# A decoder's first norm applied on ScalarE, with its transposes between the projections, and the mix for a gate made per group

### What is the reference?

```python
def _layernorm(x, axis=-1, eps=1e-05):
    m = jnp.mean(x, axis=axis, keepdims=True)
    v = jnp.var(x, axis=axis, keepdims=True)
    return (x - m) / jnp.sqrt(v + eps)

x = _layernorm(x + _L0_attn_ref(x, Wqkv, Wout))      # segments of 512, dilated keys; ends in out @ Wout.T
x = _layernorm(x + _L0_xattn_ref(x, ctx_1024))       # softmax(x @ ctx.T / 16) @ ctx
x = _layernorm(x + _L0_ffn_ref(x, ...))
# _L0_ffn_ref:
x_prev = jnp.concatenate([jnp.zeros((B, 1, C), x.dtype), x[:, :-1, :]], axis=1)
xr = mu_r * x + (1.0 - mu_r) * x_prev                # the mix for the gate
xk = mu_k * x + (1.0 - mu_k) * x_prev                # the mix for the keys
r = jax.nn.sigmoid(jnp.einsum('btc,dc->btd', xr, W_r))
k = jnp.einsum('btc,dc->btd', xk, W_k)
out = r * jnp.einsum('btc,dc->btd', jnp.square(jax.nn.relu(k)), W_v)
...
```

### What was edited?

ScalarE applies the first norm as rstd * res + shift, with shift = -mean * rstd made by two further GpSimd operations per group. TensorE's list has the transposes of group 0 between the projections of groups 2 and 3, those of group 1 behind group 3's; ScalarE's list has the copies of a group's transposes behind the norm of the next group. The mix for the gate is made for 512 tokens at a time, each with a wait for the transposes of its own group; the one for the keys stays as it was.

```diff
@@ -80,6 +80,8 @@
         mv = sb(top, "mv", [P, NT, 2])
         ve = sb(top, "ve", [P, NT])
         rstd = sb(top, "rstd", [P, NT])
+        nmean = sb(top, "nmean", [P, NT])
+        shift = sb(top, "shift", [P, NT])
         ctxH = [[sb(top, f"ctxH{b}{h}", [HF, D]) for h in range(2)] for b in range(B)]
         ctxT = [sb(top, f"ctxT{b}", [P, 2, S]) for b in range(B)]
 
@@ -451,7 +453,18 @@
                 pool.wait_ge(seen, g + 1)
                 nc.gpsimd.tensor_tensor(rstd[:, 4 * g:4 * g + 4], ve[:, 4 * g:4 * g + 4], nhalf[:, :], ALU.pow).then_inc(made, 1)
 
-            for n in (1, 2, 3):
+            def inv_std_shift(seen, made, g):
+
+                c = slice(4 * g, 4 * g + 4)
+                pool.wait_ge(seen, g + 1)
+                nc.gpsimd.tensor_tensor(rstd[:, c], ve[:, c], nhalf[:, :], ALU.pow).then_inc(made, 1)
+                nc.gpsimd.tensor_scalar(nmean[:, c], mv[:, c, 0], -1.0, None, ALU.mult).then_inc(made, 1)
+                pool.wait_ge(made, 3 * g + 2)
+                nc.gpsimd.tensor_tensor(shift[:, c], nmean[:, c], rstd[:, c], ALU.mult).then_inc(made, 1)
+
+            for g in range(NG):
+                inv_std_shift(vr[1], sd[1], g)
+            for n in (2, 3):
                 for g in range(NG):
                     inv_std(vr[n], sd[n], g)
             for g in range(NG):
@@ -510,6 +523,13 @@
             def x_copy(first, buf, t):
                 tp_copy(first + t, XT[buf][:, :, P * t:P * t + P])
 
+            def normed(n, g):
+
+                act.wait_ge(sd[n], 3 * g + 3)
+                for j in range(4):
+                    t = 4 * g + j
+                    nc.scalar.activation(X[:, t, :], res[:, g % 2, j, :], ACT.Identity, scale=rstd[:, t:t + 1], bias=shift[:, t:t + 1]).then_inc(xo[n], 1)
+
             def queries_out(g, m):
                 act.wait_ge(q_mm, 2 * g + m + 1)
                 nc.scalar.copy(qT[:, m, G * g:G * g + G], PROJ if g else NUM[m]).then_inc(q_sb, 1)
@@ -543,8 +563,15 @@
                 if g + 1 < NG:
                     queries_out(g + 1, m)
             spread_out(NG - 1)
-            for t in range(NT):
-                x_copy(TP_X1, 1, t)
+            def turned_out(g):
+                for t in range(4 * g, 4 * g + 4):
+                    x_copy(TP_X1, 1, t)
+
+            normed(1, 0)
+            for g in range(1, NG):
+                normed(1, g)
+                turned_out(g - 1)
+            turned_out(NG - 1)
             for p in range(NT // 2 + 1):
                 if p < NT // 2:
                     act.wait_ge(l_mx, p + 1)
@@ -756,20 +783,32 @@
             num_den(7)
             spread_den(NG - 1)
             pe.wait_ge(ld_ws, 80)
-            for t in range(NT):
-                pe.wait_ge(o_sb, 2 * (t // 4) + 2)
-                pe.wait_ge(s_sub, 24)
-                pe.wait_ge(w_exp, 32)
-                if t >= 4:
-                    pe.wait_ge(rs[1], t - 3)
-                accumulate(M[t % 4][:, 0:D], [(oT[:, k, P * t:P * t + P], wsT[:, 0, k, :]) for k in range(2)], pm[1])
+            def projected(g):
+                for t in range(4 * g, 4 * g + 4):
+                    pe.wait_ge(o_sb, 2 * g + 2)
+                    pe.wait_ge(s_sub, 24)
+                    pe.wait_ge(w_exp, 32)
+                    if t >= 4:
+                        pe.wait_ge(rs[1], t - 3)
+                    accumulate(M[t % 4][:, 0:D], [(oT[:, k, P * t:P * t + P], wsT[:, 0, k, :]) for k in range(2)], pm[1])
+
+            def turn_group(first, n, g):
+                for t in range(4 * g, 4 * g + 4):
+                    pe.wait_ge(xo[n], t + 1)
+                    turn_tile(first + t, X[:, t, :])
+
+            for g in range(NG):
+                projected(g)
+                if g >= 2:
+                    turn_group(TP_X1, 1, g - 2)
+            for g in (2, 3):
+                turn_group(TP_X1, 1, g)
 
             def turn_x(first, n):
                 for t in range(NT):
                     pe.wait_ge(xo[n], t + 1)
                     turn_tile(first + t, X[:, t, :])
 
-            turn_x(TP_X1, 1)
             pe.wait_ge(ld_ctx, 96)
             for p in range(NT // 2 + 2):
                 if p < NT // 2:
@@ -796,8 +835,8 @@
             turn_x(TP_X2, 2)
             pe.wait_ge(mix_sb, 2)
             for t in range(NT):
-                if t % TB == 0:
-                    pe.wait_ge(mix_sb, 2 * (t // TB) + 2)
+                if t % 4 == 0:
+                    pe.wait_ge(mix_sb, 2 * (t // 4) + 2)
                 pe.wait_ge(rs[2], NT)
                 if t >= 2:
                     pe.wait_ge(r_sb, t - 1)
@@ -805,7 +844,7 @@
             def keys(g):
                 for m in range(2):
                     u = 2 * g + m
-                    pe.wait_ge(mix_sb, 4 + 2 * (g // 2) + 2)
+                    pe.wait_ge(mix_sb, 2 * NG + 2 * (g // 2) + 2)
                     if u >= 2:
                         pe.wait_ge(kk_rel, u - 1)
                     accumulate(M[2 + m], [(wsT[:, 2, k, P * m:P * m + P], XT[0][:, k, G * g:G * g + G]) for k in range(2)], kk_mm)
@@ -1163,9 +1202,6 @@
             dve.wait_ge(ld_x, 16)
             for g in range(NG):
                 norm(1, g, plus_x(1))
-                if g:
-                    apply(1, g - 1)
-            apply(1, NG - 1)
 
             def summed(t, dst):
 
@@ -1194,19 +1230,26 @@
             tick(V.tensor_scalar(omm[:, :, :], mus[:, :, :], -1.0, 1.0, ALU.mult, ALU.add))
             settle()
             tick(V.memset(mtmp[:, :, 0:1], 0.0))
-            for n in range(2):
-                for b in range(B):
-                    dve.wait_ge(tp_out, TP_X2 + TB * b + TB)
-                    c0 = L * b
-                    if n or b:
-                        dve.wait_ge(mix_sb, 4 * n + 2 * b)
-                    for k in range(2):
-                        tick(V.tensor_scalar(mtmp[:, k, 1:L], XT[0][:, k, c0:c0 + L - 1], omm[:, k, n:n + 1], None, ALU.mult))
-                    settle()
-                    for k in range(2):
-                        dst = (mixT if n == 0 else XT[0])[:, k, c0:c0 + L]
-                        V.scalar_tensor_tensor(out=dst, in0=XT[0][:, k, c0:c0 + L], scalar=mus[:, k, n:n + 1], in1=mtmp[:, k, :],
-                                               op0=ALU.mult, op1=ALU.add).then_inc(mix_sb, 1)
+            for g in range(NG):
+                dve.wait_ge(tp_out, TP_X2 + 4 * g + 4)
+                c0, m0, m1 = G * g, 1 - g % 2, G * (g % 2)
+                if g:
+                    dve.wait_ge(mix_sb, 2 * g)
+                for k in range(2):
+                    tick(V.tensor_scalar(mtmp[:, k, m1 + m0:m1 + G], XT[0][:, k, c0 + m0 - 1:c0 + G - 1], omm[:, k, 0:1], None, ALU.mult))
+                settle()
+                for k in range(2):
+                    V.scalar_tensor_tensor(out=mixT[:, k, c0:c0 + G], in0=XT[0][:, k, c0:c0 + G], scalar=mus[:, k, 0:1], in1=mtmp[:, k, m1:m1 + G],
+                                           op0=ALU.mult, op1=ALU.add).then_inc(mix_sb, 1)
+            for b in range(B):
+                c0 = L * b
+                dve.wait_ge(mix_sb, 2 * NG + 2 * b)
+                for k in range(2):
+                    tick(V.tensor_scalar(mtmp[:, k, 1:L], XT[0][:, k, c0:c0 + L - 1], omm[:, k, 1:2], None, ALU.mult))
+                settle()
+                for k in range(2):
+                    V.scalar_tensor_tensor(out=XT[0][:, k, c0:c0 + L], in0=XT[0][:, k, c0:c0 + L], scalar=mus[:, k, 1:2], in1=mtmp[:, k, :],
+                                           op0=ALU.mult, op1=ALU.add).then_inc(mix_sb, 1)
             def squares(g):
                 for m in range(2):
                     u = 2 * g + m
```

### What does the profiler show before the change?

The page is one execution under the profiler, slowest core; times in us unless marked ns, Lnnn a source line. Parts: engine busy times, 40 slices in busy tenths (PEclk is TensorE's granted clock), DMA queues, the critical chain, the costliest instruction groups (busy, mean ns, idle before and its releaser), DMA issues.

```text
span 791.2 us, 7633 instructions
## 1 busy us (share of the span) xinstructions
PE 568.2 (72%) x2028; PEld 322.5 (41%) x2029; DVE 524.3 (66%) x1646; ACT 212.7 (27%) x537; POOL 66.5 (8%) x115
## 2 busy tenths in 40 slices
PE   8996899998899999968400000579999999750672
PEld 4333777665444444433100000545454444450651
DVE  3976857959177989882399969247050367579477
ACT  1754142522333333335200000200433443311000
POOL 1000111001000000017200000201020000000002
PEclk9998997999999999989755555569999999755587
DMA  9800000000000000001651255000043028011003
GB/s 304 269 1 1 0 1 1 0 1 1 0 1 0 0 1 0 1 0 32 97 140 24 42 112 178 2 1 0 1 177 142 0 92 333 0 42 65 0 1 106
DMA packets 30222, 42.97 MB, mean 54 GB/s; under 512 B 13964, under 2 KB 25536, under 8 KB 27492
## 3 DMA queue, kind: packets, MB, share of 16 engines
q1 hardware_dynamic: 29868, 41.63, 17.3%
q10 hardware_dynamic: 312, 0.85, 0.5%
HBM read 35.58 MB, written 6.90 MB: 54 GB/s over the span
## 4 chain that ended last, share of the span: by engine, by line
PE 49%; DVE 34%; issue 9%; ACT 3%; DVEq 2%; DMA 1%; POOL 1%; SPq 0%; POOLq 0%; ACTq 0%
PE PS L668 32%; DVE Rw L1325 4%; PE PS L718 3%; DVE acc L1298 3%; DVE stat L1061 3%; DVE Rw L1321 2%; PE PS L983 2%; PE PS L873 2%; DVEq L419 2%; DVE pr L1294 2%; DVE X L1090 1%; PE PS L697 1%; PE PS L877 1%; DVE above L1462 1%; PE PS L660 1%
## 5 line engine op out<-in xcount | busy, mean ns | idle before, releaser
L668 PE MATMUL PS<-XT,gateT 128*128 128x512 f32 x288 | 124.3, 592 | 0.7 <-issue 0.7
L668 PE MATMUL PS<-XT 128*128 128x512 f32 x256 | 113.0, 598 | 0.6 <-ACT XT L508 0.6
L882 PE MATMUL PS<-iotaf,ones 1*128 x52 | 15.0, 355 | 121.2 <-DVE Zi L1384 111.8
L452 POOL TENSOR_TENSOR rstd<-ve,nhalf 128x4 f32<-128x4 f32 x28 | 34.0, 1214 | 587.1 <-DVE ve L1066 587.1
L668 PEld LDWEIGHTS PS<-XT,gateT 128*128 128x128 f32 x288 | 54.4, 190 | 68.5 <-issue 68.5
L668 PEld LDWEIGHTS PS<-XT 128*128 128x128 f32 x256 | 47.0, 190 | 55.5 <-issue 55.3
L586 ACT ACTIVATE gs<-PS 128x512 f32<-128x512 f32 x72 | 43.0, 597 | 87.9 <-PE PS L668 85.7
L882 PEld LDWEIGHTS PS<-iotaf,ones 1*128 1x128 f32 x52 | 12.9, 306 | 124.1 <-issue 124.1
L638 ACT ACTIVATE PS<-PS 128x512 f32<-128x512 f32 x64 | 37.2, 582 | 75.1 <-PE PS L668 75.1
L1294 DVE TENSOR_TENSOR pr<-gs,Vh 128x512 f32<-128x512 f32 x64 | 43.7, 686 | 16.9 <-ACT gs L586 16.9
L508 ACT COPY XT<-PS 128x256 f32<-128x256 f32 x80 | 27.2, 373 | 84.5 <-PE PS L661 83.7
(11 more groups left out here) (231 smaller groups left out, 961.2 us busy)
## 6 DMA issues: line engine op xcount, KB each, us to landing
pwt_sb<-fn_process_input_weights SPq DMA_DIRECT2D x16, 1024.0 KB, 6.9
gateT<-in_L_attn_gate_W_t SPq DMA_DIRECT2D x1, 2304.0 KB, 11.2
XT<-in_x_t SPq DMA_DIRECT2D x4, 512.0 KB, 7.7
X<-in_x SPq DMA_DIRECT2D x1, 2048.0 KB, 14.3
XT<-n_L_ffn_input_patterns_t SPq DMA_DIRECT2D x1, 2048.0 KB, 13.5
op<-in_L_ffn_output_patterns SPq DMA_DIRECT2D x1, 2048.0 KB, 17.7
out<-X SPq DMA_DIRECT2D x4, 512.0 KB, 3.0
wave_d<-bigt SPq DMA_DIRECT2D x1, 1728.0 KB, 15.0
```

The costliest lines, as they stand in the source:

```text
L452: nc.gpsimd.tensor_tensor(rstd[:, 4 * g:4 * g + 4], ve[:, 4 * g:4 * g + 4], nhalf[:, :], ALU.pow).then_inc(made, 1)
L668: last = nc.tensor.matmul(dst, a, b_, start=i == 0, stop=i == len(parts) - 1)
L882: last = nc.tensor.matmul(KB[:, r:r + 1], ones[0:1, :], iotaf[:, bass.ds(z, 1)], start=True, stop=True)
```

### How fast was the old version?

| what | value |
|---|---|
| profiled execution | 792.89 us |
| its span in the trace | 791.2 us |
| TensorE (PE) busy | 568.2 us (72%) |
| VectorE (DVE) busy | 524.3 us (66%) |
| ScalarE (ACT) busy | 212.7 us (27%) |
| GpSimd (POOL) busy | 66.5 us (8%) |
| chain that ended last, by engine | PE 49%, DVE 34%, ACT 3%, POOL 1% |
| GpSimd, power of 128x4 (L452) | mean 1214 ns, 28 times |
| GpSimd, product of 128x16 with a constant (L496) | mean 256 ns, 8 times |
| ScalarE, copy of 128x256 from PSUM (L508) | mean 373 ns, 80 times |
| DVE, norm of one 128x256 tile (L1090) | mean 407 ns, 96 times |

### Faster or slower?

The edit cost 0.62% of the run time.

The changed kernel takes 798.48 us (median of 4 runs, 797.84 to 798.58), the kernel before 793.18 us in the same comparison: a ratio of 1.0062, 95% interval 1.0043 to 1.0082. It is slower by about 5.3 us. The profiled execution took 798.38 us, its span is 796.7 us.

The account below looks back on a forecast made before the run. VectorE was taken to pace the first norm before; after the change, ScalarE's late copies block TensorE. Logits 3.3 us later, plus 0.8 for the clock, minus 1.1 at the gate, made +3.0: 796.5 us, range 790 to 802.

Parts of the forecast that it names:

- The loop: First norm: ScalarE copies group 0's transposes only after normed group 1; TensorE turns four tiles through two buffers before last projections.
- 0.8 for the clock: TensorE behind its two longer gaps in the first norm: 0.8 us allowed for more running at a low grant.
- eight tiles at 0.48: End of the first norm: copies of group 2 start only at 103.4, then eight tiles at about 0.48 us follow.
- the terms: Whole forecast: logits 3.3 us later, 0.8 for low grant, 1.1 saved at the gate; sum +3.0 us.
- The way to the other side: Shifted gaps keep TensorE at full clock in the next stage; its projections save about 5 us: near 791, at best 788.
- Three rivals: Follow-up theories against list order in the first norm: the new route's own length, interleaving as such, the clock; no chances given.

### Why was the prediction right, and which terms were off?

The main cause of the measured slowdown (798.48 against 793.18 us) is the order of ScalarE's list against TensorE's: a group's transposes are copied out only after the whole norm of the next group, and there are two buffers for them, so TensorE stands 2.75 us in group 0 and 4.21 us in group 2, with the last projections behind the first of these. With the copies alone put ahead of the next norm the waits were 0.34 and 0.89 us, the logits of the next stage started 4.88 us earlier, of 5.48 us lost, and the kernel took 792.2 us, the kernel before 792.64 beside it.

- **The loop was foreseen and is what happened.** The forecast had the last projections start 2.75 us later; the trace has 3.10, counted from the first sum. It had the last norm on ScalarE hold up the copies of group 2; the trace shows the 4.21 us gap.
- **The logits were forecast 4.1 us later (3.3, and 0.8 for the clock) and came 5.48 us later.** Two terms were too small. A norm of one tile on ScalarE was put at 0.33 us; four take 2.07 us, 0.52 each, 0.7 us more in a group. And the clock's 0.8 us: the last projections were put at 3.5 us and took 4.71 behind the gap, and with the gaps filled so that the grant stays at 1.00, the stretch through the last projections takes 1.5 us less. GpSimd was overrated: power and two small operations take 1.5 us, not 1.9. The forecast's working also adds up wrongly at its end: 103.4 us and eight tiles at 0.48 are 107.2, not the 106.9 that it states.
- The Trainium skill, page "ScalarE: Activation LUTs", section "What ACT_TABLE_LOAD costs", says that each per-partition operand handed over as a pointer adds about 93 ns to 186 ns and 0.833 ns an element. With two of them (scale and shift) an estimate from that page of the Trainium skill is 585 ns for 256 elements; the trace has a median of 586 ns for one, with starts 0.5 us apart as they overlap. So the trace agrees with the Trainium skill, whose figures would have sized this term.
- **The mix per group was forecast to save 1.1 us, the wait of TensorE ahead of the gate's first product; here the mechanism was wrong.** With the mix alone that wait was 1.27 us, no shorter than before. The gate still started 1.6 us sooner after the second norm's last apply, because VectorE's first mix, of 512 tokens in place of 1024, is shorter, and that kernel took 788.96 us. In the changed kernel the wait was gone, but only since TensorE's transposes came late themselves: the grant stayed at 0.50 until about 152 us. The gate's start gained 0.3 us, its products took 15.38 in place of 14.05 us, and so the gate's end lies 6.65 us late, more than the 5.48 of the logits.
- **The range of 790 to 802 us held the time, and 796.5 was 2 us short; that it was no more is in part luck.** In the profiled execution the gate's end is 6.65 us late, where the terms gave 3.0. But that execution had come to the first norm 1.09 us earlier than the one before, through stages that the edit does not touch. Slower by more than 0.5%, which came, had a chance of 0.40, a little less than the 0.43 of "within 0.5%".
- **The way to the other side**, a full clock in the next stage that saves about 5 us, did not come in the profiled execution. From the logits to the second norm's first transpose the trace has 33.41 us, 33.25 before, both with a stretch at 0.50. It came in others: with the copies put first 30.67 us, and with filled gaps 28.72.

Three rivals were tried. Interleaved transposes with the norm on VectorE cost nothing clear of the noise (793.67 us, ratio 0.9996), so interleaving is not the fault. Nor does it gain: the logits start 22.47 us after the first sum, 22.33 before, because the last groups of VectorE end the stage either way. The slower route through GpSimd and ScalarE leaves a net 0.6 us at the logits once the copies come first; in the changed order its length also counts as the norm that the copies wait for. The halved clock behind the first gap makes up 1.5 us of the 5.48.

Not settled is how much of each median is the later clock. The profile of one execution tells its own, and ten executions of the changed kernel lie between 793.86 and 801.27 us. Their mean grant does not size it: run beside the kernel before, the changed one is some 1.5 us slower among executions at 0.842, 2.5 at 0.830 and 9 at 0.835.

### What carries over to other kernels?

When work moves to an engine that also empties another engine's buffers, write out both lists and look for a long block in front of a short release: here a swap of two lines let the next stage start 4.9 us earlier. An engine with 28% of its span busy is not free at the moment when it is needed. And before work is taken off an engine, ask what ends the stage: with VectorE relieved of four applies of 1.38 us, the stage ended later, because the last group's chain (statistics, power, norm, transposes, copies) had grown longer and began later.

### What did the runs show of the hardware?

- Executions of one program on one core lie several microseconds apart: 31 of the kernel before lie between 790.39 and 796.82 us, those at a mean grant of 0.830 near 796.7 and those at 0.844 near 790.9. The mix alone gave 794.0 us at 0.831 and 788.1 at 0.843. The mean grant orders them only in part, as the fastest of the 31 had 0.837. A difference of 3 us between single executions is no evidence here.
- The grant is halved at different places in kernels that differ elsewhere: products and transposes between 128 and 141 us ran at 1.2 GHz in the kernel before and at 2.4 GHz with the mix alone, 3.1 us for that stage. The Trainium skill, "TensorE: Matmul & The Clock Gate", section "What's actually happening", says the clock has two states and follows how busy TensorE has lately been; the traces agree on the two levels, and on a fall behind the gap of 2.75 us, which only the two traces of the changed kernel have at that place (0.57 and 0.66, 1.00 in the others). A long gap is not needed for a fall: just ahead of the logits the grant fell also with the copies put first (0.55), where TensorE's waits were under 1.0 us.
- An fp32 product with 512 columns is two instructions in the trace, 12 for 6 written, 5.32 us in all at the full grant, 0.44 us each.
